# Cross-attention on 8 cores: the opening's loads, banks and order of products

### What is the reference?

```python
h = _layer_norm(x, ln1_scale, ln1_offset)
qh = (h @ wq + bq)      # 16 heads of 128
kh = (ctx @ wk + bk)    # context keys, a bias key is appended
vh = (ctx @ wv + bv)    # context values, a bias value is appended
weights = softmax(qh @ kh.T / sqrt(128))
x = x + (weights @ vh) @ wo + bo
```

### What was edited?

Context and the first keys' weights lie side by side in one tensor, 887 floats per quarter and row, and come in three loads (quarter, quarter, half) into `p_all`, which the probabilities use later. The first keys get four banks of their own (`k0_ps`) and semaphores of their own, so all four heads are built up by quarters. Behind them come two tiles of values, the turn of the normed input, the third tile of values, the queries, half of the next group's first keys, and the turn of the queries. The values' weights are the second block loaded and are split by VectorE; the queries' weights are the third and are split by GpSimd, whose third chunk waits for the low parts of the input. The loads that reuse `p_all` wait for the splits.

```diff
@@ -66,7 +66,7 @@
...
 ]
-FIRST_BLOCKS = [("K", 0), ("Q", 0), ("V", 0), ("K", 1)]
+FIRST_BLOCKS = [("K", 0), ("V", 0), ("Q", 0), ("K", 1)]
 LAST_BLOCKS = [("A", 2), ("A", 3), ("B", 0), ("B", 1), ("B", 2), ("B", 3), ("LQ", 0), ("LO", 0)]
...
@@ -74,7 +74,7 @@
...
 
-POOL_BLOCKS = [name for name in BLOCKS if name in (("V", 0), ("A", 1), ("A", 2), ("LQ", 0), ("LO", 0)) or name[0] == "O"
+POOL_BLOCKS = [name for name in BLOCKS if name in (("Q", 0), ("A", 1), ("A", 2), ("LQ", 0), ("LO", 0)) or name[0] == "O"
                or name[0] == "Q" and name[1] % G]
...
@@ -115,7 +115,7 @@
...
 
-    order = [("K", 0, h) for h in range(HG)] + [("Q", 0, 0)] + [("V", 0, i) for i in range(NT)]
+    order = [("V", 0, i) for i in range(NT)] + [("Q", 0, 0)]
     for w in range(GROUPS):
...
@@ -139,7 +139,7 @@
...
     if kind == "K":
-        return ("proj_mm", NUMBER["K", w - 1, HG - 1] + 1) if w else None
+        return ("proj_mm", NUMBER["K", w - 1, HG - 1] + 1) if w > 1 else ("k0_mm", HG) if w else None
     if kind == "Q":
...
@@ -158,7 +158,7 @@
...
 
-def build(nc, x_d, ctx_d, mask_d, w_d, wv_d, par_d, pick_d, rows_d, qrow_d, vrow_d, gb_d, out_d):
+def build(nc, x_d, first_d, mask_d, w_d, wv_d, par_d, pick_d, rows_d, qrow_d, vrow_d, gb_d, out_d):
     st = ExitStack()
...
@@ -219,7 +218,8 @@
         p_sb = p_all[0:S, :].rearrange("p (s t) -> p s t", s=PS * J)
-        vbias_in = p_all[0:GROUPS, 0:2 * D].rearrange("p (k n) -> p k n", k=2)
+        first = p_all[:, 0:C * (T + D)].rearrange("p (c n) -> p c n", c=C)
+        vbias_in = p_all[0:GROUPS, C * (T + D):C * (T + D) + 2 * D].rearrange("p (k n) -> p k n", k=2)
         wv_raw = p_all[:, PR * PW:PR * PW + C * P]
...
@@ -240,6 +240,7 @@
...
         rz_wide = q_sb[:, :].rearrange("s (j k d) -> s j k d", j=J, k=KV)
+        k0_ps = (s_ps[0], s_ps[1], o_ps, y_ps)
         pv_ps = (o_ps, y_ps)
...
@@ -251,8 +252,8 @@
...
             sem(n) for n in ("x_loaded", "par_loaded", "out_stored", "rows_loaded", "q_row_loaded"))
-        ctx_loaded = [sem(f"ctx_loaded{c}") for c in range(C)]
-        first_loaded = [sem(f"first_loaded{c}") for c in range(C)]
+        first_loaded = [sem(f"first_loaded{i}") for i in range(3)]
+        k0_mm, k0_out = sem("k0_mm"), sem("k0_out")
         w_loaded = [sem(f"w_loaded{i}") for i in range(RAW)]
...
@@ -276,7 +277,7 @@
...
             sem(n) for n in ("consts", "pool_step", "kbias", "k_col", "root", "bo_add", "pads", "w_lo_pool", "last_hi"))
-        by_name = {"proj_mm": proj_mm, "y_mm": y_mm, "fc2_mm": fc2_mm, "w_lo": w_lo, "w_lo_pool": w_lo_pool}
+        by_name = {"k0_mm": k0_mm, "proj_mm": proj_mm, "y_mm": y_mm, "fc2_mm": fc2_mm, "w_lo": w_lo, "w_lo_pool": w_lo_pool}
 
...
@@ -284,12 +285,22 @@
...
             b, cols = BLOCK[name], slice(chunk * D, (chunk + 1) * D)
-            return w_split[:, slot_of(name), 0, cols], w_split[:, slot_of(name), 1, cols], w_raw[:, b % RAW, cols]
+            full = w_raw[:, b % RAW, cols] if b else first[:, chunk, T:T + D]
+            return w_split[:, slot_of(name), 0, cols], w_split[:, slot_of(name), 1, cols], full
 
...
 
+        def keys_out(w, h):
+            return proj[NUMBER["K", w, h] % 3] if w else k0_ps[h]
+
+        def wait_keys(eng, w, h):
+            if w:
+                eng.wait_ge(proj_mm, NUMBER["K", w, h] + 1)
+            else:
+                eng.wait_ge(k0_mm, h + 1)
+
         def weights(name, lo):
...
@@ -298,15 +309,11 @@
...
         def _(sp):
-            w_first = w_d[0].rearrange("p (c n) -> p c n", c=4)
-            for c in range(C):
-                sp.dma_start(ctx_in[:, c, :], ctx_d[:, c, :]).then_inc(ctx_loaded[c], 16)
-                sp.dma_start(w_raw[:, 0, c * D:(c + 1) * D], w_first[:, c, :]).then_inc(first_loaded[c], 16)
-                if c == 1:
-                    sp.dma_start(par[:, :], par_d).then_inc(par_loaded, 16)
-                    sp.dma_start(x_sb[:, :], x_d).then_inc(x_loaded, 16)
-            for b in range(1, RAW):
-                sp.dma_start(w_raw[:, b, :], w_d[b]).then_inc(w_loaded[b], 16)
+            for i, cs in enumerate((slice(0, 1), slice(1, 2), slice(2, 4))):
+                sp.dma_start(first[:, cs, :], first_d[:, cs, :]).then_inc(first_loaded[i], 16)
+            sp.dma_start(par[:, :], par_d).then_inc(par_loaded, 16)
+            sp.dma_start(x_sb[:, :], x_d).then_inc(x_loaded, 16)
+
             def load_query_row(w):
...
@@ -318,15 +325,20 @@
...
 
-                wait_low(sp, BLOCKS[b - RAW])
-                sp.dma_start(w_raw[:, b % RAW, :], w_d[b]).then_inc(w_loaded[b % RAW], 16)
-
+                if b > RAW:
+                    wait_low(sp, BLOCKS[b - RAW])
+                sp.dma_start(w_raw[:, b % RAW, :], w_d[b - 1]).then_inc(w_loaded[b % RAW], 16)
+
+            load(1)
             load_query_row(0)
+            load(2)
             sp.dma_start(vbias_in, vrow_d).then_inc(vbias_loaded, 16)
-            load(RAW)
+            load(3)
             sp.dma_start(bo[:, :, :], rows_d.partition_broadcast(S)).then_inc(rows_loaded, 16)
...
                 load(b)
+            sp.wait_ge(ctx_lo, C)
+            wait_low(sp, ("K", 0))
             sp.dma_start(wv_raw, wv_d).then_inc(wv_loaded, 16)
...
@@ -382,13 +394,13 @@
...
 
-            def split(name, behind={}, part=range(4)):
+            def split(name, other=None, behind={}, part=range(4)):
 
...
                     if c in behind:
-                        pool.wait_ge(p_norm, behind[c])
+                        pool.wait_ge(other, behind[c])
                     pool.tensor_tensor(lo, full, f32(hi), ALU.subtract).then_inc(w_lo_pool, 1)
...
@@ -397,19 +409,21 @@
...
             pool.tensor_tensor(vbias_in[:, 0, :], vbias_in[:, 0, :], vbias_in[:, 1, :], ALU.subtract).then_inc(pool_step, 1)
-            split(("V", 0))
+            split(("Q", 0), hb_lo, {2: 2})
             pool.wait_ge(pool_step, 2)
...
             pool.wait_ge(pool_step, 4)
+            pool.wait_ge(ctx_lo, C)
+            wait_low(pool, ("K", 0))
             pool.memset(p_sb[:, 0:PR, T1:PW], 0.0).then_inc(pads, 1)
...
                     if name in POOL_BLOCKS and name[0] != "A":
-                        split(name, {1: HG * w + 2, 3: HG * w + 4} if w == GROUPS - 1 else {})
+                        split(name, p_norm, {1: HG * w + 2, 3: HG * w + 4} if w == GROUPS - 1 else {})
                 if w == 0:
...
@@ -456,9 +470,7 @@
...
                 name = BLOCKS[b]
-                if b == 0:
-                    act.wait_ge(first_loaded[c], 16)
-                elif c == 0:
+                if b and c == 0:
                     act.wait_ge(w_loaded[b % RAW], loads(b))
...
@@ -468,9 +480,9 @@
...
                 n = HG * w + h
-                act.wait_ge(proj_mm, NUMBER["K", w, h] + 1)
+                wait_keys(act, w, h)
                 after(act, s_mm, n - KT + 1)
-                act.activation(kT_s[:, n % KT, 0, 1:T1], proj[NUMBER["K", w, h] % 3][:, 1:T1], ACT.Identity,
+                act.activation(kT_s[:, n % KT, 0, 1:T1], keys_out(w, h)[:, 1:T1], ACT.Identity,
                                bias=par[:, P_BK + n:P_BK + n + 1]).then_inc(k_hi, 1)
...
@@ -514,9 +526,6 @@
...
             def input_hi(times):
-
-                if times == 0:
-                    act.wait_ge(par_loaded, 16)
                 act.wait_ge(ht_mm, times + 1)
...
@@ -661,25 +670,25 @@
             for c in range(C):
-                act.wait_ge(ctx_loaded[c], 16)
-                act.activation(ctx_s[:, 0, c, 1:T1], ctx_in[:, c, :], ACT.Copy).then_inc(ctx_hi, 1)
+                if c < 3:
+                    act.wait_ge(first_loaded[c], 16)
+                act.activation(ctx_s[:, 0, c, 1:T1], first[:, c, 0:T], ACT.Copy).then_inc(ctx_hi, 1)
                 split(0, c)
-            split_all(("Q", 0))
+            split_all(("V", 0))
+            act.wait_ge(par_loaded, 16)
             key_hi(0, 0)
             key_hi(0, 1)
-            split_all(("V", 0), range(0, 1))
-            input_hi(0)
-            split_all(("V", 0), range(1, 4))
+            value_hi(0, 0)
             key_hi(0, 2)
             key_hi(0, 3)
-            split(BLOCK["K", 1], 0)
-            split(BLOCK["K", 1], 1)
+            split_all(("Q", 0), range(0, 3))
+            input_hi(0)
+            split_all(("Q", 0), range(3, 4))
+            value_hi(0, 1)
+            split_all(("K", 1), range(0, 1))
+            value_hi(0, 2)
+            split_all(("K", 1), range(1, 4))
             queries_hi(0)
-            split(BLOCK["K", 1], 2)
-            split(BLOCK["K", 1], 3)
-            value_hi(0, 0)
-            value_hi(0, 1)
-            value_hi(0, 2)
             for w in range(GROUPS - 1):
...
@@ -835,7 +844,10 @@
...
                     pe.wait_ge(q_lo, w + 1)
-                pe.wait_ge(proj_out, NUMBER["K", w, h] + 1)
+                if w:
+                    pe.wait_ge(proj_out, NUMBER["K", w, h] + 1)
+                else:
+                    pe.wait_ge(k0_out, h + 1)
                 pe.wait_ge(k_col, n + 1)
...
```

(62 more changed lines are left out.)

### Where does the old version spend its time?

How to read it: one execution, slowest core, us unless ns; L and a number is a source line. 1 busy time by engine, 2 the same in 40 slices (tenths; PEclk the granted TensorE clock), 3 DMA queues, 4 the chain that set the end, 5 groups by cost and what they waited for, 6 DMA issues and landing times.

```text
span 336.9 us, 5267 instructions; the slowest of 8 cores (329.3 to 336.9 us)
## 1 busy us (share of the span) xinstructions
PE 307.7 (91%) x1784; PEld 265.4 (79%) x1784; DVE 248.8 (74%) x523; ACT 210.6 (63%) x487; POOL 135.8 (40%) x148
## 2 busy tenths in 40 slices
PE   2748999999999999999999999999988999998972
PEld 2636898899889989978988998998887788976552
DVE  2587578786686887796886685868888699289944
ACT  3481567757476866565686574677658758379940
POOL 0355157286046416024351760761427820870001
PEclk9977999999999999999999999999999799999998
DMA  6994761743635383330734634345543288300000
GB/s 147 317 267 132 271 236 24 262 136 130 230 96 190 125 273 120 137 118 24 261 126 152 227 147 157 125 135 201 192 139 123 114 262 308 113 0 0 2 0 28
DMA packets 9849, 50.92 MB, mean 151 GB/s; under 512 B 1336, under 2 KB 2312, under 8 KB 4336
## 3 DMA queue, kind: packets, MB, share of 16 engines
q1 hardware_dynamic: 9568, 50.57, 45.0%
q0 software_dynamic: 256, 0.03, 0.1%
HBM read 50.33 MB, written 0.23 MB: 150 GB/s over the span
## 4 chain that ended last, share of the span: by engine, by line
PE 64%; issue 10%; DVE 8%; DMA 6%; POOL 5%; ACT 3%; SPq 2%; POOLq 0%; DVEq 0%; ACTq 0%
PE bank L790 55%; DMA w_raw<-in_w 6%; PE bank L866 4%; PE bank L848 3%; POOL w_split L392 3%; DVE w_split L1256 3%; DVE hb_s L1256 2%; PE bank L868 2%; POOL w_split L451 1%; DVE p_all L1284 1%; ACT w_split L467 1%; SPq L304 1%; PE bank L831 1%; DVE v_s L1256 1%; POOL w_split L447 1%
## 5 line engine op out<-in xcount | busy, mean ns | idle before, releaser
L392 POOL TENSOR_TENSOR w_split<-w_raw,w_split 128x512 fp32r<-128x512 f32 x72 | 93.1, 1320 | 54.8 <-ACT w_split L467 52.4
L467 ACT ACTIVATE w_split<-w_raw 128x512 fp32r<-128x512 f32 x168 | 93.1, 626 | 15.9 <-DMA w_raw<-in_w 13.6
L790 PE MATMUL bank<-ctx_s,w_split 128*128 128x376 f32 x396 | 77.5, 342 | 3.7 <-DVE kT_s L1266 3.1
L790 PEld LDWEIGHTS bank<-ctx_s,w_split 128*128 128x128 f32 x396 | 68.3, 191 | 4.9 <-DVE kT_s L1266 3.3
L1256 DVE TENSOR_TENSOR w_split<-w_raw,w_split 128x512 fp32r<-128x512 f32 x96 | 67.4, 744 | 6.0 <-ACT w_split L467 6.0
L790 PE MATMUL bank<-w_split,ctx_s 128*128 128x512 f32 (+1 forms) x288 | 71.1, 396 | 0.0
L790 PEld LDWEIGHTS bank<-w_split,ctx_s 128*128 128x128 f32 (+1 forms) x288 | 52.7, 186 | 11.8
L790 PE MATMUL bank<-w_split,hb_s 128*112 128x512 f32 x144 | 39.2, 424 | 4.3 <-DVE hb_s L1256 4.3
L383 POOL DMA_DIRECT2D v_s<-vbias_s x8 | 4.6, 570 | 81.1 <-DVE v_s L1256 81.1
L790 PEld LDWEIGHTS bank<-w_split,hb_s 128*112 128x112 f32 x144 | 26.2, 189 | 12.7 <-DVE hb_s L1256 4.9
L488 ACT ACTIVATE p_all<-bank,nmax 112x376 f32<-112x376 f32 x32 | 18.2, 571 | 18.2 <-DVE nmax L1277 18.2
(11 more groups left out here) (137 smaller groups left out, 477.5 us busy)
## 6 DMA issues: line engine op xcount, KB each, us to landing
w_raw<-in_w SPq DMA_DIRECT2D x42, 1024.0 KB, 5.2
q_row<-in_qrow SPq DMA_DIRECT2D x9, 224.0 KB, 6.0
w_raw<-in_w SPq DMA_DIRECT2D x4, 256.0 KB, 6.8
bo<-in_rows SPq DMA_DIRECT2D x1, 896.0 KB, 13.8
ctx_raw<-in_ctx SPq DMA_DIRECT2D x4, 187.5 KB, 5.6
bo<-in_gb SPq DMA_DIRECT2D x1, 448.0 KB, 8.4
p_all<-in_pick SPq DMA_DIRECT2D x1, 264.0 KB, 7.9
p_all<-in_wv SPq DMA_DIRECT2D x1, 256.0 KB, 7.1
```

Source lines behind the costliest of these rows:

```text
L392: pool.tensor_tensor(lo, full, f32(hi), ALU.subtract).then_inc(w_lo_pool, 1)
L467: act.activation(hi, full, ACT.Copy).then_inc(w_hi, 1)
L790: mm = pe.matmul(out, l(a), r(b), start=(i == 0 and k == 0), stop=(i == len(pairs) - 1 and k == len(PASSES) - 1))
```

### How long did it take before?

| | |
|---|---|
| time, median of 3 runs | 339.68 us (337.7 to 339.71) |
| profiled execution | 338.88 us, span 336.9 us on the slowest core |
| spans of the 8 cores | 329.3 to 336.9 us |
| TensorE busy | 307.7 us, 91% |
| VectorE, ScalarE, GpSimd busy | 74%, 63%, 40% |
| granted TensorE clock, mean of the slowest core | 0.98 |
| bytes moved in the first, second, third fortieth of the span | 147, 317, 267 GB/s |

### What happened to the run time?

New time over old: 0.9884, so faster.

The changed kernel takes 335.28 us (335.06 to 335.63, 4 runs) against 339.69 us (337.7 to 339.92, 4 runs): 4.41 us less, a ratio of 0.9884 with a 95% interval of 0.9846 to 0.9922. The forecast was 332.0 us. Ratios, and means over executions, leave out the executions in which one die is over 1% longer than the other at a lower clock and those over 1.5% above the fastest of their kernel (10 of 31 of the kernel before where the first four experiments ran, eight of them at 340.77 to 342.62 us); medians and ranges keep all.

The account below looks back on a forecast made before the run. The prediction took the opening's waits and low clock as the loss: first scores at 33.5 instead of 41.5 us, so 8.0 us off 339.7 gives 331.7, taken as 332.0 us for a small DMA margin; range 328.5 to 336.5.

Parts of the forecast that it names:

- The sum up to the first scores: Opening: start 6.1, key products to 10.8, value and query products 11.6, turns 1.1, slow first nine 1.4, waits 2.5: 33.5 us.
- The new waits behind the query weights: Opening: queries, key columns and query turn chained behind GpSimd's late split; 2.5 us, 1.3 of them between turn and scores.
- The first products: Start of TensorE's work: the first quarter lands as one piece, so the start slips from 5.67 to about 6.1 us.
- the reading of what made the 41.5 us: Opening, up to the first scores: two losses, waits (5.67, 1.46, 3.53, 1.56 us) and speed at granted clock 0.50.
- what the opening gives up reaches the end nearly whole: From first scores to end: TensorE hardly waits after 28.4 us, so the opening's 8.0 us come off 339.7 us.
- The hole as the largest loss: Ahead of the fourth head's key products: a wait of 3.53 us that should go, with its low clock.
- The wait inside the queries: Opening, within the query products: 1.56 us, listed among the waits.
- The low clock: Fourth head's products after the long wait: clock 0.50, 12 products in 4.13 us against 9 in 1.80; should go.
- The rival that the prediction named: Opening: query weights' late low halves lengthen the wait chain 4 us, clock halves for 4 more; 340 us, no separate chance.
- The wide loads: Opening: three wide loads deliver context and keys' weights by about 10 us, not 13.9.

Follow-up runs that it names:

- the first four experiments: Kernel before with GpSimd held for the input, 337.58 us; keys read out first, 340.79; both, 338.81. Changed kernel with GpSimd not held, 336.25 us.
- the wide hold: Kernel before, with GpSimd splitting the first values' weights only after VectorE's low parts of query weights and input: 337.06 us, ratio 0.9916.

### Why was the prediction right in its range and 3.3 us too low?

**The main cause** of the 4.4 us is that VectorE's operations on the queries' path are no longer held up beside GpSimd's weight splits. In the profiled execution of the kernel before, two of eight cores had VectorE's two low parts of the input last 5.73 and 5.86 us instead of 0.8 us, while GpSimd did four subtractions of 128x512 back to back, and both cores ended at 336.9 us where the others took 329.3 to 334.3 us. The time is that of the slowest core. The proof is a run of its own: with GpSimd made to wait until VectorE had done the input and the query weights, and nothing else changed, the kernel before took 337.06 us, a ratio of 0.9916 (0.9885 to 0.9947), against 0.9884 for the whole change: 2.9 of 3.9 us by the ratios (the 4.4 us are the difference of the medians). With the wide loads alone, the pair lasted 5.6 to 5.95 us on all eight profiled cores, and the kernel was slower, 1.0043 (1.001 to 1.0076).

**The sum up to the first scores** forecast them at 33.5 us instead of 41.5 us, on the slowest core. They started at 33.67 us, a gain of 7.8 us where 8.0 were forecast. That close a hit is partly luck. The new waits behind the query weights were put at 2.5 us and measured 0.42 + 1.00 + 1.29 = 2.7 us; but 0.23 us ahead of the third quarter and 0.43 and 0.64 us for the values' weights came on top, which the sum did not have. The first products started at 5.44 us, not the 6.1 us forecast, and made up for half of that. And 33.67 us is nearly the earliest of eight cores, set against the latest of before; the reading of what made the 41.5 us missed, as below.

**The step that failed: "what the opening gives up reaches the end nearly whole".** It was read from one core, and the time is that of the slowest of eight. The two profiled executions show where the 7.8 us went:

- The latest of the eight cores started its first scores at 41.50 us before and at 34.99 us after: 6.5 us, not 7.8.
- Another 0.9 us goes right behind them. From the first scores to the first product with the values it takes 7.8 us on every core before, and 8.7 us on seven of eight after (9.4 us on the eighth). So the next group's first query product comes at 50.83 us on the latest core before and at 45.19 us after: 5.6 us.
- From there to the end the latest core took 286.1 us before and 287.4 us after. That leaves 4.3 us; the slowest spans, 336.9 and 332.7 us, are 4.2 us apart.

Core 5 of before, with no hold-up and no low clock, ended after 329.3 us, and no core of the changed kernel that was profiled ended before 329.9 us. Over all executions the middle core gained 2.5 to 3.0 us (333.8 and 334.3 us before, on two chips, 331.4 us after), the slowest 4.5 to 5.1 us (337.4 and 337.9 to 332.8). The spans of all cores, 329.3 to 336.9 us, were known before the change and did not enter the forecast.

**The hole as the largest loss.** The prediction gave the 3.5 us ahead of the fourth head's keys the first place. With the keys read out of their banks before the query weights were split, that wait shrank to 0.7 us, and the kernel took 340.79 us, a ratio of 1.0017 (0.9984 to 1.0051). The wait came back ahead of the queries. The wait inside the queries, 1.56 us, released by VectorE's low part of the input, was listed as one wait of several; what stood behind it, two VectorE operations in 5.73 us beside four of GpSimd in 5.18 us, was not in the reasoning.

**The low clock.** The prediction was right that it would go: from 20.5 to 24.7 us the granted clock was 0.50 before and 1.00 after on the slowest core, and on all eight cores of the changed kernel it stayed 1.00 until 30 us. Before, it was 0.50 to 0.63 in that stretch on seven cores and 1.00 only on core 5, the fastest: there the fourth head's 12 products took 2.33 us, on core 0 4.13 us, so the low clock costs 1.8 us in these products. What it is worth in the time was not measured by a run of its own, and it may be much of what the middle core gained. The rival that the prediction named, a clock that falls in the new waits, did come on one core: behind them core 6 ran at 0.75 and 0.76 from 33 to 40 us, and lost 0.8 us there against the others.

**The wide loads.** The prediction gave them 4 us of earlier weights, from 13.9 to about 10 us. Measured on the slowest cores was a start of the last cast at 11.71 us, 2.2 us earlier, and over all eight cores only 1.1 us (12.3 against 13.4 us in the mean). With eight narrow loads put back into the changed kernel it was 12.5 us, the values' weights came 1.0 us later, and the ratio was 0.9893 (0.9831 to 0.9956).

**A loss late in the kernel** was not foreseen either. The slowest core of after was 7.0 us ahead when the MLP's second product began (268.72 against 275.73 us), and 4.15 us ahead at its end. In between, TensorE waited 1.98 us for the last low part, and the 24 products behind that took 4.61 us, as the timeline of core 7 after shows:

```profile
276.33 3.06 PE L1018 MATMUL bank<-w_split,v_s 128*112 128x256 f32 x24 [0.21 <-DVE v_s L1268]
281.38 4.61 PE L1018 MATMUL bank<-w_split,v_s 128*112 128x256 f32 x24 [1.98 <-DVE v_s L1268]
```

The granted clock was 1.00 up to the wait and 0.63 from 281.4 to 286.0 us. ScalarE had stood 1.88 us for a weight load just before. The other seven cores waited there at most 1.4 us. Why the load came late on this core stays open; no run was made for it. For the time it hardly mattered: without it core 3 would have been the slowest, with 332.6 us.

**Still open** is what the last 0.3% are, from holding GpSimd alone (0.9916) to the whole change (0.9884). The intervals overlap. Holding GpSimd left the hole and the low clock ahead of the fourth head in place (12 products in 4.13 us on its slowest core) and brought the middle core only 0.9 of its 2.5 to 3.0 us; so the rest must come from the order, the clock or the loads, and they weren't told apart. The narrow loads made the middle core 1.4 us longer, within a ratio that shows no difference, and the keys read first together with the wide hold were not run.

### What carries over to other kernels?

Where the time is that of the slowest core, read the opening on all cores, and compare the latest before with the latest after. What every core loses and what only the slow ones lose have different causes, and a large wait on the slowest core is no sign of which of the two it is. Look for VectorE rows whose mean is many times that of the same shape elsewhere (5.73 us for two, against 0.8), and for GpSimd rows beside them; order the two by a wait so that what TensorE needs goes first, and hold GpSimd for every such operation, not for one. An earlier load can make a kernel slower if it lines these two up.

### What was not expected of the hardware?

- VectorE was held not for one GpSimd operation of 1.3 us but for four in a row, and once for a small one ahead of them too: 6.71 us for a subtraction of 128x512 that takes 0.69 us. GpSimd did its four in 4.9 to 5.2 us at the same time. Where they took about 5.8 us, or GpSimd had to wait for ScalarE between them, VectorE got in: 0.8 to 2.4 us. On seven cores of the changed kernel without its hold it got in after 1.9 us (GpSimd's four took 5.4 us), on the eighth after 4.40 us (5.0 us), so it isn't settled who wins.
- It is a matter of tenths of a microsecond. In the kernel before, and with the wide loads alone or the keys read first, 12 of 24 cores had GpSimd's first split of the four and VectorE's pair start within 0.30 us of each other, and the pair took 5.6 us or more on all of them; the 12 others started 0.49 us or more apart, and took 0.7 to 2.4 us. So one program had the hold-up on two cores of eight (before), on one, for another operation (GpSimd held for the input alone), or on all (wide loads).
- TensorE's first 24 products of 376 columns took 5.87 us and the next 24 took 4.36 us, all at a granted clock of 1.00 in the record; the second rate is 0.18 us a product.
